# Patch embedding on one core: 19 products of 128 pixel rows for each half of a unit, where there were 21 of 112

## The chip, the cores and the metric

One core of one Trainium2 chip runs the whole model block in a single launch. The metric is device time in microseconds (us), the median of the runs shown. TensorE (PE) does the matrix products, PEld is its weight load, VectorE is DVE, ScalarE is ACT, GpSimd is POOL, and SyncE (SP) issues all DMA transfers.

## What is computed

64 images of 3 x 224 x 224 are cut into 8 x 8 patches of 28 x 28 pixels. Each patch is a row of 2352 numbers and is projected to 128 features. A class token goes in front and 128 text tokens behind, an attention over landmarks and a mixture of 8 experts (each with attention, a hidden layer of 512 and two norms) follow.

```python
patches = X.reshape(B, C, 8, 28, 8, 28).transpose(0, 2, 4, 1, 3, 5).reshape(B, 64, 2352)
tokens = jnp.einsum('bpi,hi->bph', patches, W) + b          # W: (128, 2352)
tokens = jnp.concatenate([cls, tokens], axis=1) * pos_embed
h = jnp.concatenate([tokens, text], axis=1)
h = h + attention(layernorm(h))
h = h + experts(layernorm(h))
```

All of it is in float32, but for some 16-bit operands in the experts' attention. The edit concerns the `einsum` in the second line.

## The kernel before

The 64 images go in 8 **units** of 8 images. A unit runs through 8 **bodies** e = 0 to 7, one for each expert, and each body has 17 **places** t = 0 to 16 at which a piece of other work is set between the expert's own instructions. Every engine has its own program, written out in the same order of bodies and places. Semaphores tie the engines together, so the order of each engine is fixed by the source. In body e, PE computes the attention weights and sums of expert e (`shifted_scores`, `weigh_values`: the first half of the body, up to place 8), the hidden layer of expert e - 1 and the score maxima of expert e + 1 (`first`, `second`, `maxima`: places 8 to 15). I call the two parts the softmax stage and the maxima stage.

Work of different units overlaps. While unit u runs its experts, the landmark attention of unit u + 1 is set between them in bodies 0 to 5, and the **patch embedding of unit u + 2** in bodies 6 and 7. Two shortened passes ahead of unit 0, called u = -2 (bodies 6 and 7 only) and u = -1, have no experts yet: there the same code stands with little around it. So the embedding runs eight times, for u = -2 to 5: twice before the experts start and six times between them.

A unit is embedded in two **halves** of 4 images, 4 x 64 = 256 columns. A half is a sum of `KJ` products into the PSUM tile `pL`; before, `KP` is 112 rows of pixels and `KJ` is 2352 / 112 = 21. `tokw` holds the weights, `patches` the pixels, with 3 slots of `PJ` = 7 products, each filled by one DMA (a part). Parts 0 to 2 are the first half, parts 3 to 5 the second, and part p lies in slot p % 3. `embed(c, k)` (L638 to L651) issues product k of the 42, which waits for its part where a part begins, and tells `embedded_part` or `embedded` where one ends. `landmarks` sets the products at their places:

```python
if c.unit(2) and e == 6:
    for k in range(KJ * t // TICKS, KJ * (t + 1) // TICKS):       # TICKS = 17
        embed(c, k)
if c.unit(2) and e == 7 and 4 <= t < 16:
    for k in range(KJ * (t - 4) // 12, KJ * (t - 3) // 12):
        embed(c, KJ + k)
```

When a half is done, DVE adds bias and position into `hA` (L1444, `embedded_half`), which frees `pL`.

SP issues the loads of the patches by `load_patches` (L359): the three parts of a first half in body 1, all at once; parts 3, 4 and 5 each when the products have released its slot, the first in body 6 once product 6 is done, the second at the end of body 6, the third in body 7 behind the other transfers of that body (`stack`, L378 to L392, which writes the operands of the next expert's attention to memory and reads them back, and `load_att`, L368). The very first three parts are loaded at the start (L342), behind `const` and `tokw` and ahead of `shared`, the text, `outw`, `hidb` and `hidw`.

Of the kernel before, what the change touches and what calls it, by code (L numbers as in the profile page):

```python
# [14 lines left out]
D = 128  # L15
H = 8
DH = D // H
NP = 64
# [16 lines left out]
NU = B // UB  # L35
# [7 lines left out]
FCH = F // D  # L43
KP = 112
KJ = 3 * 28 * 28 // KP
PJ = KJ // 3
SCALE = DH ** -0.5
# [39 lines left out]
def build(nc, x_in, xt_in, xr_in, const_in, shared_in, tokw_in, eatt_in, effn_in, outw_in, hidw_in, hidb_in, out):  # L87
    with ExitStack() as ctx:
# [8 lines left out]
        shared = sb("shared", [128, SW])  # L97
        tokw = sb("tokw", [KP, KJ, D])
        patches = sb("patches", [KP, 3, PJ, 4 * NP])
# [95 lines left out]
        pL = ctx.enter_context(nc.psum_tensor("pL", [128, 512], F32))  # L195
# [14 lines left out]
        s_patch = [sem(f"s_patch{i}") for i in range(3)]  # L210
# [127 lines left out]
        def _(sp):  # L338
            sp.dma_start(const[:, :], const_in).then_inc(s_const, 16)
            sp.dma_start(tokw[:, :, :], tokw_in).then_inc(s_tokw, 16)  # L340
            for part in range(3):
                sp.dma_start(patches[:, part], x_in[0, part]).then_inc(s_patch[part], 16)  # L342
            sp.dma_start(shared[:, :], shared_in).then_inc(s_shared, 16)
# [9 lines left out]
            def unit(c, bodies):  # L353
                def load_patches(part):
                    if c.static:
                        rows = x_in[c.u + 2, part]
                    else:
                        rows = x_in[bass.ds(c.u + 2, 1), part].rearrange("a p k c -> (a p) k c")
                    sp.dma_start(patches[:, part % 3], rows).then_inc(s_patch[part % 3], 16)  # L359

# [134 lines left out]
        def _(pe):  # L495
            mm = nc.tensor.matmul
# [140 lines left out]
            def embed(c, k):  # L637
                hf, j, part = k // KJ, k % KJ, k // PJ  # L638
                if k % PJ == 0:
                    pe.wait_ge(s_patch[part % 3], c.by(32) + 64 + (part // 3 + 1) * 16)  # L640
                if k == 0:
                    at_least(pe, ctx_ready, c.by(UB) + 2 * UB)
                    if c.static and c.u == -2:
                        pe.wait_ge(folded_ready, 4)
                if k == KJ:
                    pe.wait_ge(embeddings_ready, c.by(2) + 5)
                done = mm(pL[:, 0:4 * NP], tokw[:, j, :], patches[:, part % 3, k % PJ, :], start=(j == 0), stop=(j == KJ - 1))  # L647
                if j == KJ - 1:
                    done.then_inc(embedded, 1)
                if k % PJ == PJ - 1 and part < 2:  # L650
                    done.then_inc(embedded_part, 1)  # L651
# [351 lines left out]
            for r in range(2):  # L1003
                pe.wait_ge(s_hidw, 16 * (r + 1))
                hidw = g[:, :, :].rearrange("p c n -> p (c n)")
                for e in range(4):
                    for k in range(FCH):
                        at = e * (F + 1)
                        j = (4 * r + e) * FCH + k
# [777 lines left out]
```

## Time and profile before

| | |
|---|---|
| median of 3 runs | 2503.01 us (2500.06 to 2505.19) |
| profiled execution, its time | 2501.83 us |
| its span in the trace | 2500.0 us |
| PE / PEld / DVE / ACT / POOL busy | 89% / 68% / 61% / 58% / 15% |
| mean busy share of the 16 DMA engines | 41% |
| mean granted clock of PE | 0.967 of full speed |

All trace times are from that one execution, in us from the span's start. A product of float32 operands stands in the trace as two records of weight load and two of matmul, so that "x2" in the timeline is one product of the source and "x4" two. The records' durations overlap one another, since matmuls are pipelined. What a product costs is therefore read from the distance between the starts of instructions, not from its own duration. The clock of PE has two levels, 2.4 GHz (granted clock 1.00) and 1.2 GHz (0.50).

### The profile page before, as it was taken

The numbers are of one execution on the slowest core, as the hardware profiler recorded it, in microseconds if no ns is written. First come the engines' busy times: TensorE is split into PE (matmuls) and PEld (weight loads), VectorE is DVE, ScalarE is ACT, GpSimd is POOL, SyncE is SP. The second block draws the span as 40 slices with busy tenths as digits, with TensorE's granted clock in tenths as the row PEclk, the third lists the DMA queues.
The fourth block names the chain that finished last, engine by engine and source line by source line (L and its number), as shares of the span: only waits on it lengthen the run. The fifth ranks groups of instructions, "written<-read, shape, count | busy, mean of one in ns | idle before, by whom it ended". The sixth has DMA issues, their size and how long they took to land.

```text
span 2500.0 us, 62125 instructions
## 1 busy us (share of the span) xinstructions
PE 2217.7 (89%) x23744; PEld 1692.8 (68%) x23744; DVE 1530.5 (61%) x4075; ACT 1438.8 (58%) x2457; POOL 378.5 (15%) x332
## 2 busy tenths in 40 slices
PE   2756899999999899999999999999999999889986
PEld 2635667777777677777777777777777777667664
DVE  4143577556775577556775577656775567666652
ACT  0031377556665567556775577656675467656664
POOL 0020022111210122101220122101220112110101
PEclk9857999999999999999999999999999999999997
DMA  3302443445344444445444444444445334444441
GB/s 101 98 1 70 133 122 116 121 135 153 120 124 142 132 124 130 126 138 152 122 127 144 122 133 127 138 138 137 125 126 146 107 107 134 122 131 134 146 131 54
DMA packets 196043, 305.50 MB, mean 122 GB/s; under 512 B 19992, under 2 KB 139864, under 8 KB 195400
## 3 DMA queue, kind: packets, MB, share of 16 engines
q1 hardware_dynamic: 195768, 301.64, 41.1%
q8 instruction: 197, 3.23, 0.5%
q14 instruction: 78, 0.64, 0.1%
HBM read 202.78 MB, written 98.79 MB: 121 GB/s over the span
## 4 chain that ended last, share of the span: by engine, by line
PE 71%; ACT 11%; DVE 8%; issue 6%; DMA 3%; SPq 1%; POOL 0%; ACTq 0%; DVEq 0%; POOLq 0%
PE pB L631 11%; PE pA L627 10%; PE pA L500 7%; PE pB L500 7%; PE pS L550 7%; PE pL L647 6%; PE pC L585 4%; PE pL L673 4%; PE pA L505 4%; ACT pt L1026 3%; PE pS L572 3%; ACT r L1026 2%; DMA qd<-qh 1%; ACT L1229 1%; ACT kh L1026 1%
## 5 line engine op out<-in xcount | busy, mean ns | idle before, releaser
L1393 DVE TENSOR_REDUCE mx<-pS 70x4 f32<-70x280 f32 x1024 | 410.4, 441 | 197.9 <-PE pS L550 193.8
L1026 ACT ACTIVATE pt<-pS,lncount 70x560 f32<-70x560 f32 x512 | 369.4, 721 | 179.5 <-PE pS L572 176.7
L1026 ACT ACTIVATE g<-pA,bf1c 128x280 f32<-128x280 f32 x512 | 246.2, 493 | 367.4 <-PE pA L627 366.6
L631 PE MATMUL pB<-g,effn 128*128 128x280 f32 x1024 | 351.1, 434 | 5.1 <-ACT g L1026 3.0
L1405 DVE COPY cxd<-pC 128x140 f32<-128x140 f32 x512 | 154.2, 301 | 286.3 <-PE pC L585 282.4
L627 PE MATMUL pA<-y,effn 128*128 128x280 f32 x1024 | 319.2, 404 | 1.8 <-DVE y L1425 1.5
L550 PEld LDWEIGHTS pS<-ks,qs 127*70 127x70 f16 x4096 | 210.9, 115 | 84.2 <-DVE mx L1393 20.5
L550 PE MATMUL pS<-ks,qs 127*70 127x70 f16 x4096 | 241.5, 201 | 21.9 <-DMA qs<-qd 9.6
L572 PE MATMUL pS<-qs,ks 128*70 128x140 f16 x2048 | 214.8, 227 | 40.4 <-ACT pt L1026 37.0
L572 PEld LDWEIGHTS pS<-qs,ks 128*70 128x70 f16 x2048 | 161.7, 112 | 125.9 <-ACT pt L1026 62.3
L585 PE MATMUL pC<-pt,vtok 128*32 128x70 f32 x8192 | 231.9, 231 | 5.8 <-issue 1.7
L1276 POOL TENSOR_TENSOR r<-r,grow 128x560 f32<-128x560 f32 x64 | 88.0, 1375 | 891.1 <-ACT r L1026 891.1
L627 PEld LDWEIGHTS pA<-y,effn 128*128 128x128 f32 x1024 | 191.0, 190 | 46.6 <-issue 2.7
L585 PEld LDWEIGHTS pC<-pt,vtok 128*32 128x32 f32 x8192 | 144.4, 109 | 76.1 <-issue 32.7
L647 PE MATMUL pL<-patches,tokw 112*128 112x256 f32 x672 | 188.2, 398 | 1.1 <-DVE hA L1444 0.7
L631 PEld LDWEIGHTS pB<-g,effn 128*128 128x128 f32 x1024 | 159.5, 191 | 18.6 <-issue 7.3
L647 PEld LDWEIGHTS pL<-patches,tokw 112*128 112x128 f32 x672 | 124.1, 195 | 26.6 <-issue 1.5
L1271 POOL TENSOR_SCALAR chosen<-lms 112x320 bf16<-112x320 f32 x64 | 64.5, 1008 | 365.7 <-DVE lms L1464 365.7
L673 PE MATMUL pL<-klm,qxf 128*128 128x135 f32 x640 | 117.0, 317 | 0.0
L1284 POOL TENSOR_TENSOR acc<-acc,c 128x560 f32<-128x560 f32 x64 | 88.2, 1378 | 183.9 <-DVE c L1438 136.5
L1258 POOL TENSOR_TENSOR probs<-probs,rden 112x355 f32<-112x355 f32 x64 | 50.9, 796 | 367.3 <-DVE rden L1492 367.3
L1264 POOL TENSOR_TENSOR qxf<-const,qf 128x560 f32<-128x560 f32 x64 | 81.2, 1274 | 157.2 <-DVE qf L1588 157.2
(196 smaller groups left out, 3764.3 us busy)
## 6 DMA issues: line engine op xcount, KB each, us to landing
patches<-x_in SPq DMA_DIRECT2D x48, 784.0 KB, 6.6
sumsd<-cxd SPq DMA_DIRECT2D x64, 560.0 KB, 2.9
effn<-effn_in SPq DMA_DIRECT2D x64, 514.0 KB, 3.6
kd<-kh SPq DMA_DIRECT2D x192, 140.0 KB
qd<-qh SPq DMA_DIRECT2D x192, 140.0 KB
ks<-kd SPq DMA_DIRECT2D x64, 420.0 KB, 4.2
qs<-qd SPq DMA_DIRECT2D x128, 210.0 KB, 3.4
cx<-sumsd SPq DMA_DIRECT2D x64, 280.0 KB
```

The lines of the kernel that those rows point to most:

```text
L500: last = mm(psum[:, k, 0:HC], lhsT, halves(rhs)[:, k], start=start, stop=stop)
L505: last = mm(psum[0:NT, b // 4, (b % 4) * D:(b % 4 + 1) * D], x[:, tokens(b)], weight, start=True, stop=True)
L550: last = mm(pS[0:NT, hf, i * NT:(i + 1) * NT], qs[0:SHIFT, e % 2, h, tokens(b)], ks[0:SHIFT, e % 2, h // 2, tokens(b)], start=True, stop=True)
L572: last = mm(o, ks[0:KS, e % 2, p, tokens(b)], qs[0:KS, e % 2, 2 * p:2 * p + 2, tokens(b)], start=True, stop=True)
L585: last = mm(pC[s:s + 32, at:at + NT], vtok[e % 2][:, b * H + h, :], w, start=True, stop=True, tile_position=(0, s))
L627: mm(pA[:, hf, 0:HC], ef(f, "w1", k * D, (k + 1) * D), halves(x1[:, :])[:, hf], start=True, stop=True).then_inc(hidden_done, 1)
L631: last = mm(pB[:, hf, 0:HC], ef(f, "w2", k * D, (k + 1) * D), halves(g[:, k, :])[:, hf], start=(k == 0), stop=(k == FCH - 1), skip_group_c ...
L647: done = mm(pL[:, 0:4 * NP], tokw[:, j, :], patches[:, part % 3, k % PJ, :], start=(j == 0), stop=(j == KJ - 1))
L673: last = mm(pL[:, at:at + NTP + SEGS], qxf[:, b % 2, j * RP:j * RP + 128], klm[:, b, :], start=True, stop=True)
L1026: return nc.scalar.activation(out_, in_, f, **kw)
L1393: V.tensor_reduce(mx[:, b // 4, 4 * hf:4 * hf + 4, b % 4], pS[0:NT, hf, 0:HC].rearrange("p (h t) -> p h t", h=4), AX, ALU.max)\
L1405: V.tensor_copy(cxd[:, :, tokens(b)], pC[:, 0:2 * NT].rearrange("p (s t) -> p s t", s=2)).then_inc(sums_ready, 1)
```

## The change

`KP` becomes 128, so a half takes ceil(2352 / 128) = 19 products. 19 x 128 is 2432, and the 80 rows behind the last pixel are zeros, in the weights and in the pixels; the arrays are laid out so ahead of the launch. A half has parts of 7, 7 and 5 products. The weights in SBUF shrink from 21 to 19 blocks of 128 columns, the slots of the pixels keep their size. Names and conditions that counted k in parts of 7 now count j within its half.

```diff
-KP = 112
-KJ = 3 * 28 * 28 // KP
-PJ = KJ // 3
+KP = 128
+KJ = -(-3 * 28 * 28 // KP)
+PJ = -(-KJ // 3)
+PL = KJ - 2 * PJ
@@
             for part in range(3):
-                sp.dma_start(patches[:, part], x_in[0, part]).then_inc(s_patch[part], 16)
+                n = PL if part == 2 else PJ
+                sp.dma_start(patches[:, part, 0:n], x_in[0, part, :, 0:n]).then_inc(s_patch[part], 16)
@@
-                    sp.dma_start(patches[:, part % 3], rows).then_inc(s_patch[part % 3], 16)
+                    n = PL if part % 3 == 2 else PJ
+                    sp.dma_start(patches[:, part % 3, 0:n], rows[:, 0:n]).then_inc(s_patch[part % 3], 16)
@@
             def embed(c, k):
-                hf, j, part = k // KJ, k % KJ, k // PJ
-                if k % PJ == 0:
+                hf, j = k // KJ, k % KJ
+                part = 3 * hf + j // PJ
+                if j % PJ == 0:
                     pe.wait_ge(s_patch[part % 3], c.by(32) + 64 + (part // 3 + 1) * 16)
@@
-                done = mm(pL[:, 0:4 * NP], tokw[:, j, :], patches[:, part % 3, k % PJ, :], start=(j == 0), stop=(j == KJ - 1))
+                done = mm(pL[:, 0:4 * NP], tokw[:, j, :], patches[:, part % 3, j % PJ, :], start=(j == 0), stop=(j == KJ - 1))
                 if j == KJ - 1:
                     done.then_inc(embedded, 1)
-                if k % PJ == PJ - 1 and part < 2:
+                if j % PJ == PJ - 1 and part < 2:
                     done.then_inc(embedded_part, 1)
@@
-    tokw = np.ascontiguousarray(a["L0_tok_W"].T.reshape(KJ, KP, D).transpose(1, 0, 2))
+    pixels = 3 * 28 * 28
+    tokw = np.zeros((KJ * KP, D), f32)
+    tokw[0:pixels] = a["L0_tok_W"].T
+    tokw = np.ascontiguousarray(tokw.reshape(KJ, KP, D).transpose(1, 0, 2))
@@
+    x = np.concatenate([x, np.zeros((NU, 2, 3 * PJ * KP - pixels, 4 * NP), f32)], axis=2)
```

The loops over places are unchanged in text, but `KJ` in them is now 19. The order on PE between the experts differs at six places of each unit. The first is place 4 of body 6. PE before, in the softmax stage (`pS` scores, `pC` weighted sums, `pA<-r` the second variance of the norm, `pL<-patches` the embedding):

```order
L572 MATMUL pS<-qs,ks 70x140 x4
L585 MATMUL pC<-pt,vtok 32x70 x8
L647 MATMUL pL<-patches,tokw 128x256 x2
L500 MATMUL pA<-r,const 128x280 x2
L572 MATMUL pS<-qs,ks 70x140 x4
```

And PE there after the change:

```order
L577 MATMUL pS<-qs,ks 70x140 x4
L590 MATMUL pC<-pt,vtok 32x70 x8
L653 MATMUL pL<-patches,tokw 128x256
L505 MATMUL pA<-r,const 128x280 x2
L577 MATMUL pS<-qs,ks 70x140 x4
```

One product of the pair is gone; the same happens at place 12 of body 6 and at place 6 of body 7. The second place is the maxima stage of body 7, places 11 to 13, PE before (`pS<-ks,qs` maxima, `pB<-g` and `pA<-y` the hidden layer, L560 the transpose of the maxima):

```order
L647 MATMUL pL<-patches,tokw 128x256 x2
L550 MATMUL pS<-ks,qs 70x70 x8
L631 MATMUL pB<-g,effn 128x280
L627 MATMUL pA<-y,effn 128x280
L647 MATMUL pL<-patches,tokw 128x256
L550 MATMUL pS<-ks,qs 70x70 x8
L631 MATMUL pB<-g,effn 128x280
L627 MATMUL pA<-y,effn 128x280
L560 MATMUL pC<-const,mx 32x70
L647 MATMUL pL<-patches,tokw 128x256 x2
```

After the change:

```order
L653 MATMUL pL<-patches,tokw 128x256
L555 MATMUL pS<-ks,qs 70x70 x8
L636 MATMUL pB<-g,effn 128x280
L632 MATMUL pA<-y,effn 128x280
L653 MATMUL pL<-patches,tokw 128x256 x2
L555 MATMUL pS<-ks,qs 70x70 x8
L636 MATMUL pB<-g,effn 128x280
L632 MATMUL pA<-y,effn 128x280
L565 MATMUL pC<-const,mx 32x70
L653 MATMUL pL<-patches,tokw 128x256
```

Two, one, two products have become one, two, one. No place is left without a product that had one. On SP the order of transfers stays; the loads of patches change their shape. SP in body 7 before, from the second late part on:

```order
L359 DMA patches<-x_in 112x1792
L378 DMA kd<-kh 8x16x560
```

And after, where the third part of each half has 128x1280:

```order
L364 DMA patches<-x_in 128x1792
L383 DMA kd<-kh 8x16x560
```

Each of these loads has 128 rows now, and two in three keep their row length.

## Rows read from the trace of the kernel before

**Rows 1.** The page: busy time, share, count of each engine; the chain by engine.

```profile
PE 2217.7 (89%) x23744; PEld 1692.8 (68%) x23744; DVE 1530.5 (61%) x4075; ACT 1438.8 (58%) x2457; POOL 378.5 (15%) x332
...
PE 71%; ACT 11%; DVE 8%; issue 6%; DMA 3%; SPq 1%; POOL 0%; ACTq 0%; DVEq 0%; POOLq 0%
```

**Rows 2.** The page's costliest groups: busy us, mean ns, idle before.

```profile
L647 PE MATMUL pL<-patches,tokw 112*128 112x256 f32 x672 | 188.2, 398 | 1.1 <-DVE hA L1444 0.7
```

**Rows 3.** Timeline of PE, body 7, maxima stage: start, us, instructions, idle before.

```profile
1091.01 0.44 PE L550 MATMUL pS<-ks,qs 127*70 127x70 f16 x8
...
1092.30 1.03 PE L647 MATMUL pL<-patches,tokw 112*128 112x256 f32 x4
1093.17 0.44 PE L550 MATMUL pS<-ks,qs 127*70 127x70 f16 x8
...
1094.46 0.60 PE L647 MATMUL pL<-patches,tokw 112*128 112x256 f32 x2
1094.90 0.43 PE L550 MATMUL pS<-ks,qs 127*70 127x70 f16 x8
```

**Rows 4.** Timeline of all engines, body 6, softmax stage, places 4 and 5.

```profile
1042.40 0.72 ACT L1026 ACTIVATE pt<-pS,lncount 70x560 f32<-70x560 f32 x1 [1.29 <-PE pS L572]
...
1043.18 0.27 PEld L572 LDWEIGHTS pS<-qs,ks 128*70 128x70 f16 x4 [0.21 <-ACT pt L1026]
```

**Rows 5.** The same in body 7, place 6.

```profile
1081.85 0.71 ACT L1026 ACTIVATE r<-pA,epsc 128x560 f32<-128x560 f32 x1
...
1082.91 0.72 ACT L1026 ACTIVATE pt<-pS,lncount 70x560 f32<-70x560 f32 x1 [0.35 <-PE pS L572]
```

**Rows 6.** Timeline of PE and SP, pass u = -2: both halves, and loads from part 3.

```profile
77.17 11.32 PE L647 MATMUL pL<-patches,tokw 112*128 112x256 f32 x42 [0.45 <-DVE bf1c L1367]
...
82.47 17.27 SPq L359 DMA_DIRECT2D patches<-x_in  x6
...
89.16 9.30 PE L647 MATMUL pL<-patches,tokw 112*128 112x256 f32 x42 [0.67 <-DVE hA L1444]
```

**Rows 7.** Timeline of all engines, pass u = -1, bodies 6 and 7.

```profile
218.96 0.74 DVE L1624 COPY xn<-pA 128x560 f32<-128x560 f32 x1 [3.11 <-ACT rs L1026]
220.25 1.11 PE L500 MATMUL pA<-rs,const 128*128 128x280 f32 x4
...
243.68 0.69 PE L550 MATMUL pS<-ks,qs 127*70 127x70 f16 x8 [7.15 <-DMA qs<-qd]
```

**Rows 8.** The start: PE's first instruction, and DMA packets from 0 to 22 us.

```profile
20.16 0.77 PE L996 MATMUL pA<-const,cxd 128*128 128x128 f32 x2 [20.16 <-DMA cxd<-outw_in]
...
DMA packets 1371, 6.30 MB, mean 287 GB/s; under 512 B 411, under 2 KB 411, under 8 KB 1131
```

**Rows 9.** Loads of patches, us to landing, bodies 6 and 7; later transfers; their reader.

```profile
DMA to landing us min/median/max: 5.1/5.2/5.2
...
1079.04 0.82 SPq L392 DMA_DIRECT2D qs<-qd  x2
...
1085.58 0.46 PE L550 MATMUL pS<-ks,qs 127*70 127x70 f16 x8
...
qs<-qd SPq DMA_DIRECT2D x2, 210.0 KB, 3.6
```

**Rows 10.** Matmul groups of PE with 70 and with 128 rows: busy us, mean ns.

```profile
L872 PE MATMUL pB<-htok,textrow 70*128 70x128 f32 x128 | 17.6, 296 | 1.1 <-ACT htok L1026 1.1
L505 PE MATMUL pB<-shared,xn 128*70 128x128 f32 x128 | 17.4, 295 | 0.9 <-DVE klm L1592 0.9
```

**Rows 11.** Windows: stretch, busy us (count) of each engine, granted clock, DMA share, GB/s.

```profile
504.00:508.00 4.00, 3.87 (x12) 2.76 (x12) 0.82 (x2) 0.76 (x2) 0.00 (x0) 0.57 0.70 206
```

**Rows 12.** Timeline of PE where that fall begins.

```profile
504.13 1.90 PE L500 MATMUL pA<-z,const 128*128 128x280 f32 x4 [0.77 <-DVE gate L1502]
```

**Rows 13.** Timeline of SP's queue, body 1, behind the three parts of patches.

```profile
883.74 0.67 SPq L450 DMA_DIRECT2D cx<-sumsd  x1
...
887.89 0.33 SPq L401 DMA_DIRECT2D shiftd<-shift  x1
```

More of the change, by code:

```diff
@@ L1774 @@
     hidb = np.ascontiguousarray(a["L0_ffn_bf1"].reshape(E, FCH, D).transpose(2, 0, 1))
-    x = a["x"].reshape(NU, 2, 4, 3, 8, 28, 8, 28).transpose(0, 1, 3, 5, 7, 2, 4, 6).reshape(NU, 2, KJ, KP, 4 * NP)
+    x = a["x"].reshape(NU, 2, 4, 3, 8, 28, 8, 28).transpose(0, 1, 3, 5, 7, 2, 4, 6).reshape(NU, 2, pixels, 4 * NP)
+    x = np.concatenate([x, np.zeros((NU, 2, 3 * PJ * KP - pixels, 4 * NP), f32)], axis=2)
     arrays = dict(x_in=np.ascontiguousarray(x.reshape(NU, 6, PJ, KP, 4 * NP).transpose(0, 1, 3, 2, 4)), xt_in=np.ascontiguousarray(a["x_txt"].T),
```

## The prediction, written before the changed kernel ran

> **What bounds the kernel now.** I read the page first, for busy time and the chain that ended last. PE is busy 89% of the span, DVE 61%, ACT 58%, and PE holds 71% of the chain [rows 1]. A busy PE is not proof that PE is the limit, so the timeline of PE around the embedding came next. What the reader is to see there is that the starts follow one another without an idle note. In the maxima stage of body 7 the same group, the maxima (L550), starts at 1091.01, 1093.17 and 1094.90. The first interval holds two products of the embedding and takes 2.16 us, the second holds one and takes 1.73 us [rows 3]. The difference, **0.43 us for one product**, comes out in full, so in this stage the time of a place is PE's time. The page has 672 matmul records of the embedding, two to a product, so 336 products in 8 runs of 42, with 1.1 us of idle time ahead of all of them together [rows 2]. A second price comes from the pass u = -2, where a half stands alone: 21 products in 9.30 us, 0.443 us each [rows 6].
>
> **The product itself.** 42 products of a unit become 38, so 8 x 4 = 32 are gone, 24 of them between experts and 8 in the two passes ahead. Those that stay stream the same 256 columns but use 128 rows. No row shows a product of 256 columns at 128 rows. The nearest pair is two groups with 128 columns, one over 70 rows at a mean of 296 ns and one over 128 rows at 295 ns [rows 10]. From this I take the price of the additional 16 rows as nothing. As the other end I take a price in proportion to the rows, which is a rival below.
>
> The Trainium skill, "TensorE: Matmul & The Clock Gate", section "Part 1: The HAM clock gate", says that the throttled state is the default and that activity is what releases the throttle. A change that takes activity off PE could lower the clock by that rule; no row at these places bears on that, and the rival on the clock below is priced without it.
>
> **Six units between experts.** The order shows where the pairs became single products. *Body 6, place 4*, softmax stage. Behind it, the ACT operation for the weights (`pt`) at 1042.40 had waited 1.29 us for PE, so ACT has slack and follows PE by the full 0.43 [rows 4]. Then a place with one product is next: PE's weight load waits 0.21 us for ACT at 1043.18 [rows 4]. With one product the ring of PE scores, ACT weights, PE scores is just about as long as PE's own work. This wait exists already and does not grow, since both of its ends move. *Body 6, place 12*, maxima stage: 0.43 in full, by the interval above. *Body 7, place 6*, softmax stage: the next weights on ACT start at 1082.91 after a wait of 0.35 for PE, and ahead of them ACT is busy until 1081.85 + 0.71 = 1082.56 [rows 5]. So the gain is 0.35, and ACT is next to bind. *Body 7, places 11 to 13*: two, one, two products become one, two, one, net one product, 0.43, as each of these intervals has a measured counterpart with the new number of products [rows 3]. A unit gains 0.43 + 0.43 + 0.35 + 0.43 = 1.64 us, six units **9.84 us**.
>
> **Pass u = -2.** Nothing else runs here; PE goes from one half to the other over DVE's `hA` [rows 6]. Four products by 0.443 are 1.77 us. Against it stand the loads: part 3 is asked for when product 6 is done, which the edit does not move, while PE needs it two products earlier. Loads of this size take 5.2 us to land in a later unit [rows 9]. It is asked for at 82.47 and so lands near 87.7, and PE's second half starts at 89.16 [rows 6]. A transfer of 112 rows gives each of 16 DMA engines 7 rows and one of 128 gives it 8. If the landing time grows in that ratio it is 5.9, 0.7 more, and part 3 lands at 88.4; PE would want it at 89.16 - 2 x 0.443 = 88.3. Parts 4 and 5 are queued behind it and are later by as much or more. Between no wait and 0.7 I take 0.3, and **1.47 us** stay.
>
> The Trainium skill, "DMA: Bandwidth & Descriptors", section "Anatomy of one DMA — SWDGE (gpsimd) path", gives a fixed 2.0 us and 436 GB/s for a transfer. By it my estimate for 784 KB is 3.84 us and for 896 KB 4.10. That fit is for the other path of issue, and the measured 5.2 us [rows 9] does not bear it out; by its growth of 0.26 the sum would come out as good as unchanged, so the measurement decides.
>
> **Pass u = -1.** In body 6, five products stand between two steps of a norm, and four will. The norm's second product (L500) starts at 220.25, and DVE, on which it also depends, ends at 218.96 + 0.74 = 219.70 [rows 7]. With one product less PE would be there 0.43 earlier, at 219.82, and DVE's result is then 0.1 old: I take 0.35. The run of 12 becomes 11, 0.43. In body 7 the products up to place 7 are followed by a wait of 7.15 us for the transfer of `qs` [rows 7], so the one taken out there is worth nothing; of those behind it one net product goes, at a place where DVE's maxima are close to PE, between 0 and 0.43; I take 0.38, as PE still has two products at most places. Together **1.16 us**.
>
> **The start.** PE's first instruction waits until 20.16 us for `outw`, behind all earlier loads of SP [rows 8]. Weights and first pixels grow from 112 to 128 rows: 128 x 19 x 512 B against 112 x 21 x 512 B is 40 KB, and the pixels, twice that width, 80 KB. At 287 GB/s [rows 8] 120 KB take **0.43 us more**, on the path, as nothing else can start.
>
> **The later loads.** In body 1 three parts come at once, 80 KB more in all, 0.3 to 0.4 us. Behind them SP's read-back of the sums (L450) is issued at 883.74 and SP is next wanted at 887.89 [rows 13], which covers it. In body 7 the part ahead of `stack` delays the operands of the next expert. The last of them, `qs`, is issued at 1079.04 + 0.82 and takes 3.6 us, so it is there at 1083.5; PE reads it at 1085.58 [rows 9]. Slack 2.1 us; the change takes 0.35 of it on PE's side and at most 0.7 on the transfer's, and 1.0 is left. I cost these edits at nothing; without that cover each microsecond would come back six times.
>
> **Sum.** 9.84 + 1.47 + 1.16 - 0.43 = **12.0 us** faster. The profiled execution took 2501.83 and would take 2489.8; the median of the runs stands 1.2 above it, 2503.0, and gives **2491.0**.
>
> **The rivals.**
>
> *The rows cost.* If a product took time in proportion to its rows, 0.443 x 128/112 = 0.506, a half would take 19 x 0.506 = 9.62 instead of 9.30, 16 halves 5.1 us more, and with the start the time would be **2508.5**. It decides at 9.30 / 19 = 0.489 us per product, 10% more than now. Against it speaks that 70 and 128 rows cost the same [rows 10]; for it, that no row has exactly this shape. 3%. This is the case that ends slower.
>
> *ACT takes it back.* In the softmax stage the ring over ACT already binds where one product stands [rows 4]. If ACT sets the pace at both places, (0.43 + 0.35) x 6 = 4.7 us are lost and the time is **2495.7**. Against it: ACT's waits of 1.29 and 0.35 for PE [rows 4, 5]. 12%.
>
> *The operands come late.* If a load of 128 rows took 3 us longer instead of 0.7, the slack of 2.1 - 0.35 would be overrun by 1.25 in each of six units, 7.5 us, and the time is **2498.5**. For it: the pixels are the largest loads between experts and stand right ahead of `stack`. Against: nothing but the row count changes. 4%. Beyond 4 us it would cancel the gain.
>
> *The clock.* Between 504 and 508 us the granted clock was 0.57 (part of it at 1.2 GHz), after PE had waited 0.77 us for DVE [rows 11, 12]. Such a fall costs 4 x (1 - 0.57) = 1.7 us; what PE ran first in it is a step of 1.90 us [rows 12]. The change shifts everything behind it by some microseconds, so that falls can come or go. One or two of them, either way, are 3.4 us and belong to the range. One more in each of the six units is 10 us and leaves **2501.2**, no change. 4%.
>
> *It does not do what it says.* The order shows 38 products a unit and no other step moved, so I give this 1%, at 2503.
>
> **How the numbers follow.** The forecast with its own spread, 2487 to 2494, has 72%. Another 4% is for more gain than that, as when falls of the clock vanish. The predicted time is 2491.0. For the range I take 32 x 0.443 = 14.2 us and a clock better by one fall and a half as the low end, near 2486.5, and at the high end the rival on ACT with a fall more, 2497. Outside are the late operands, the clock, the rows and the null, about 12%, and I leave some for what I have not seen. A measurement of this kernel can tell about 0.2%, 5 us, from no change. Faster by more than that: the forecast, more gain, nearly all of the ACT rival, 0.87. Within it: late operands, clock and null, 0.09. Slower: the rows, and a heavier form of the other two, 0.04.
>
> **What would show it.** The page should have 608 records of the embedding with a mean near 398 ns and 128 rows. In the maxima stage every interval with one product should be 1.73 us and with two 2.16. At place 6 of body 7, ACT's wait of 0.35 should be gone. PE should start near 20.6 instead of 20.16. PE's waits for `qs` between experts should not grow. A product over 0.45 us, or a new wait for a DMA ahead of L550, would show the sum wrong; a mean granted clock off 0.967 by 0.002 or more would mean that part of the difference is the clock's.

## The result: 2481.6 us, faster than the range allowed

| | before | after |
|---|---|---|
| median (range) | 2503.1 us (2500.06 to 2505.19, 4 runs) | 2481.6 us (2478.2 to 2484.11, 4 runs) |
| ratio, 95% interval | | 0.9914 [0.9896, 0.9932] |
| profiled execution, its time / span | 2501.83 / 2500.0 us | 2479.38 / 2477.6 us |
| mean granted clock of PE | 0.967 | 0.969 |

The change takes off 21.5 us, not the 12.0 of the sum, and the result lies 4.9 us under the low end of the range. The sign was right, the size was not.

The page of the kernel after, lines as in [rows 1, 2]:

```profile
PE 2200.1 (89%) x23680; PEld 1676.6 (68%) x23680; DVE 1537.3 (62%) x4075; ACT 1436.8 (58%) x2457; POOL 378.6 (15%) x332
...
PE 71%; ACT 11%; DVE 8%; issue 6%; DMA 3%; SPq 1%; POOL 0%; DVEq 0%; ACTq 0%; POOLq 0%
...
L653 PE MATMUL pL<-patches,tokw 128*128 128x256 f32 x608 | 174.7, 401 | 1.1 <-DVE hA L1450 0.7
```

The embedding has 608 records with a mean of 401 ns, against 672 of 398 ns, and still 1.1 us of idle time ahead of all of them. That is what the prediction wanted to see. But DVE, whose work the diff does not touch, is busy 6.8 us longer (1537.3 against 1530.5). No term of the sum had this, and I come back to it.

**Where the 22.4 us of the two profiled executions lie.** I marked five points that exist in both programs: PE's first instruction, the first product on `onehot` (L727 before, L733 after) and the first one-row product on `sentinel` (L670, L676) in the pass u = -1, DVE's first `shift<-pC` (L1399, L1405), which closes that pass, and the end.

| stretch | before | after | difference | by the prediction |
|---|---|---|---|---|
| to PE's first instruction | 20.16 | 16.22 | -3.94 | +0.43 |
| to `onehot` (holds pass u = -2) | 82.25 | 81.43 | -0.82 | -1.47 |
| to `sentinel` | 16.98 | 12.71 | -4.27 | 0 |
| to the first `shift` (rest of u = -1) | 132.95 | 130.55 | -2.40 | -1.16 |
| to the end (holds the six units) | 2247.66 | 2236.69 | -10.97 | -9.84 |

Two lines stand out: the start, where even the sign was wrong, and 4.27 us in a stretch that the change does not touch. The experiments go after these two first.

### The profile page after: what moved, and what is told of

The parts are those of the page before. It is cut to its first block, busy times and chain, and to the rows that moved or that the text cites. A ratio compares the mean times of both kernels' runs of the same rounds, so it can differ in the third digit from the quotient of the medians.

```text
span 2477.6 us, 61997 instructions
## 1 busy us (share of the span) xinstructions
PE 2200.1 (89%) x23680; PEld 1676.6 (68%) x23680; DVE 1537.3 (62%) x4075; ACT 1436.8 (58%) x2457; POOL 378.6 (15%) x332
## 4 chain that ended last, share of the span: by engine, by line
PE 71%; ACT 11%; DVE 8%; issue 6%; DMA 3%; SPq 1%; POOL 0%; DVEq 0%; ACTq 0%; POOLq 0%
PE pB L636 11%; PE pA L632 10%; PE pB L505 7%; PE pA L505 7%; PE pS L555 7%; PE pL L653 6%; PE pC L590 4%; PE pL L679 4%; PE pA L510 4%; ACT pt L1032 3%; PE pS L577 3%; ACT r L1032 2%; DMA qd<-qh 1%; ACT kh L1032 1%; ACT L1235 1%
## 5 line engine op out<-in xcount | busy, mean ns | idle before, releaser
L1399 DVE TENSOR_REDUCE mx<-pS 70x4 f32<-70x280 f32 x1024 | 410.6, 441 | 192.1 <-PE pS L555 187.2
L555 PEld LDWEIGHTS pS<-ks,qs 127*70 127x70 f16 x4096 | 210.9, 115 | 86.1 <-DVE mx L1399 20.5
L555 PE MATMUL pS<-ks,qs 127*70 127x70 f16 x4096 | 241.7, 201 | 23.3 <-DMA qs<-qd 9.9
L653 PE MATMUL pL<-patches,tokw 128*128 128x256 f32 x608 | 174.7, 401 | 1.1 <-DVE hA L1450 0.7
L653 PEld LDWEIGHTS pL<-patches,tokw 128*128 128x128 f32 x608 | 112.4, 196 | 25.1 <-issue 1.6
L505 PE MATMUL pA<-z,const 128*128 128x280 f32 x256 | 79.4, 434 | 27.7 <-DVE lmv L1610 9.3
```

Of the source, the lines that this page charges most:

```text
L505: last = mm(psum[:, k, 0:HC], lhsT, halves(rhs)[:, k], start=start, stop=stop)
L555: last = mm(pS[0:NT, hf, i * NT:(i + 1) * NT], qs[0:SHIFT, e % 2, h, tokens(b)], ks[0:SHIFT, e % 2, h // 2, tokens(b)], start=True, stop=True)
L1399: V.tensor_reduce(mx[:, b // 4, 4 * hf:4 * hf + 4, b % 4], pS[0:NT, hf, 0:HC].rearrange("p (h t) -> p h t", h=4), AX, ALU.max)\
```

## The experiments

### Why the start is shorter

PE's first instruction after the change, as in [rows 8]:

```profile
16.22 0.77 PE L1002 MATMUL pA<-const,cxd 128*128 128x128 f32 x2 [16.22 <-DMA cxd<-outw_in]
```

It waits for the same transfer, `outw`, behind more bytes, and has it 3.94 us sooner. The view of DMA from 0 to 22 us, in 40 slices of 0.55 us, first of before:

```profile
GB/s 0 0 0 124 239 371 501 425 313 254 215 235 371 267 228 261 326 235 300 326 235 300 287 287 326 248 300 261 287 319 217 309 380 400 452 419 403 448 433 164
```

And of after:

```profile
GB/s 0 0 0 168 292 380 442 486 354 407 354 486 340 417 430 417 443 456 443 402 387 419 416 412 402 394 402 466 386 448 403 388 45 0 0 0 0 0 0 0
```

The reader should look at the shape, not at the mean. Before, the rate is some 280 GB/s from the tenth slice to the thirty-first and then jumps to over 400. The first part is `tokw` and the pixels, with 112 rows each; the second is `shared`, `outw` and `hidw`, with 128. After, it is near 400 all the way. The mean of 287 GB/s in [rows 8], which I used, hid two rates. The issues say the same: size, and us to landing. Before:

```profile
patches<-x_in SPq DMA_DIRECT2D x3, 784.0 KB, 12.7
tokw<-tokw_in SPq DMA_DIRECT2D x1, 1176.0 KB, 8.0
...
cxd<-outw_in SPq DMA_DIRECT2D x1, 520.0 KB, 15.7
```

After:

```profile
patches<-x_in SPq DMA_DIRECT2D x2, 896.0 KB, 9.0
tokw<-tokw_in SPq DMA_DIRECT2D x1, 1216.0 KB, 6.5
...
cxd<-outw_in SPq DMA_DIRECT2D x1, 520.0 KB, 11.9
```

`tokw` is 40 KB larger and lands 1.5 us sooner. In the records of single packets, a row of 7168 bytes of the pixels took 395 ns at the start with loads of 112 rows and 272 ns with 128 (medians), and 424 ns in the later loads of 112 rows. My theory: a load of all 128 rows moves each row faster. The rivals were that fewer products or longer rows do it, or the place of the bytes. The runs below separate these.

**All loads with 128 rows, 21 products over 112 of them:**

```diff
-        tokw = sb("tokw", [KP, KJ, D])
-        patches = sb("patches", [KP, 3, PJ, 4 * NP])
+        tokw = sb("tokw", [128, KJ, D])
+        patches = sb("patches", [128, 3, PJ, 4 * NP])
...
-        done = mm(pL[:, 0:4 * NP], tokw[:, j, :], patches[:, part % 3, k % PJ, :], ...)
+        done = mm(pL[:, 0:4 * NP], tokw[0:KP, j, :], patches[0:KP, part % 3, k % PJ, :], ...)
```

The 16 rows more are zeros, ahead of the launch.

> The kernel before with one part of the change alone: weights and pixels are loaded in 128 rows (16 of them zeros), and there are still 21 products of 112 rows for each half. Theory of the load rate: a row of 7168 bytes took 424 ns where a load has 112 rows and 272 ns where it has 128, so the first loads are over 3 us earlier although they carry 14% more bytes; PE's first instruction comes near 17 us instead of 20.16, and the time is 2496 to 2500, by how much the clock falls between 100 and 120 us as well. The same rate stands at all later loads of patches, which hide anyway. Theory that only the number of products matters: no earlier start and 2503, or 0.4 us later for the bytes.

Measured: 2498.45 us (2494.12 to 2500.06, 10 runs), ratio 0.998 [0.9967, 0.9993]. PE's first instruction stands at 17.18 us. That is 2.98 us under before with 0.52 MB more to move, so the row count of the load does this part, with the number of products unchanged.

**The same, with the products over all 128 rows:**

```diff
-        done = mm(pL[:, 0:4 * NP], tokw[0:KP, j, :], patches[0:KP, part % 3, k % PJ, :], ...)
+        done = mm(pL[:, 0:4 * NP], tokw[:, j, :], patches[:, part % 3, k % PJ, :], ...)
```

> As the run with loads of 128 rows and 21 products, but each product runs over all 128 rows. If rows are free: 0.43 us from place to place for one product as before, and the time of that run within 1 us. If a product costs in proportion to its rows: 0.49 us for one product and 5 to 10 us more (336 products by up to 0.063 = 21 us at the most, 16 halves of 21).

Measured: 2497.78 us (2495.47 to 2500.72, 10 runs) on the same chip, ratio 0.9977 [0.9967, 0.9987], start at 17.31. From 112 to 128 rows in 336 products nothing changes that can be measured, so the rows of a product are free here and the rival on the rows is gone.

**Only the start's loads with 128 rows**, the later ones with 112, all else as before:

```diff
-                    sp.dma_start(patches[:, part % 3], rows).then_inc(s_patch[part % 3], 16)
+                    sp.dma_start(patches[0:KP, part % 3], rows[0:KP]).then_inc(s_patch[part % 3], 16)
```

> The kernel before, with 21 products of 112 rows, where only the loads at the start have 128 rows and the later loads of pixels have 112. Theory: only the start is on the path, so this is the run with all loads at 128 rows again, 2498 to 2499; the packets of 7168 bytes take 272 ns at the start and near 424 ns later. If the later loads matter between experts, this is slower than that run by more than 2 us. The clock: if a fall between 100 and 110 us belongs to the 21 products, it is there again.

Measured: 2498.96 us (2493.5 to 2506.09, 10 runs), ratio 0.9995 [0.9983, 1.0007], start at 17.08. Inside one execution the packets took 272 ns in the start's loads and 420 ns in the later ones, of the same 7168 bytes. The trace is clear. The median is not: its interval goes from 4.3 us faster to 1.8 slower, which holds the 3.08 us of the start and also nothing.

**Ten more loads behind the end of the changed kernel**, each alone, with different rows:

```diff
+            for lo, n in ((0, 128), (0, 112), (16, 112), (0, 96), (32, 96), (0, 64), (0, 80), (0, 48), (0, 128), (0, 112)):
+                sp.dma_start(patches[lo:lo + n, 0], x_in[0, 0, lo:lo + n]).then_inc(s_try, 16)
+                done += 16
+                sp.wait_ge(s_try, done)
```

> The changed kernel, and behind its last store ten loads of pixels, one at a time, each of rows of 7168 bytes: 128, 112, 112 from partition 16 on, 96, 96 from partition 32 on, 64, 80, 48, 128 and 112 rows. It takes some 50 us longer for that. Theory one, fewer than 128 rows are slow since each DMA engine's rows no longer fall on partitions of its own: 112, 96 and 80 rows have packets of 400 ns or more, 128 has 272. Theory two, 112 is slow as 7 rows to an engine is odd, and 96 or 64 rows are as fast as 128. Theory three, the packets were slow because of the other traffic of the kernel: here nothing else runs and all are near 272 ns.

They stand in SP's timeline as one group:

```profile
2475.34 42.75 SPq L500 DMA_DIRECT2D patches<-x_in  x10
```

| rows | time of the transfer's packets, us | median packet, ns |
|---|---|---|
| 128 (twice) | 3.33, 3.23 | 272, 272 |
| 112 (twice) | 3.94, 3.90 | 393, 400 |
| 112 from row 16 | 3.71 | 386 |
| 96 | 3.52 | 435 |
| 96 from row 32 | 3.27 | 361 |
| 80 | 3.03 | 382 |
| 64 | 2.50 | 483 |
| 48 | 2.10 | 382 |

A load of 112 rows takes 0.6 us longer than one of 128, though it is 112 KB smaller. There is no step at some count: every load with under 128 rows has slower packets, from 361 to 483 ns. The source is the same tensor each time and nothing else runs, so neither the place of the bytes nor other traffic is needed for it: theories two and three are out. Theory one had the direction, but of the six loads with 112, 96 or 80 rows only two reached its 400 ns. Why a packet is slower stays open. The table also says where more rows stop paying: a load of 80, 64 or 48 rows is over sooner (3.03, 2.50, 2.10 us) than one of 128. This execution took 2525.36 us, a single run.

**The changed kernel, the start's loads cut in 112 and 16 rows.** This goes backwards from the change, with its very bytes and places:

```diff
-            sp.dma_start(tokw[:, :, :], tokw_in).then_inc(s_tokw, 16)
+            sp.dma_start(tokw[0:112], tokw_in[0:112]).then_inc(s_tokw, 16)
+            sp.dma_start(tokw[112:128], tokw_in[112:128]).then_inc(s_tokw, 16)
...
-                sp.dma_start(patches[:, part, 0:n], x_in[0, part, :, 0:n]).then_inc(s_patch[part], 16)
+                sp.dma_start(patches[0:112, part, 0:n], x_in[0, part, 0:112, 0:n]).then_inc(s_patch[part], 16)
+                sp.dma_start(patches[112:128, part, 0:n], x_in[0, part, 112:128, 0:n]).then_inc(s_shared, 16)
```

> The changed kernel, in which each of the first loads of weights and pixels (those that TensorE's first product waits for) is cut in two transfers, one of 112 rows and one of 16. Bytes, places and products are the changed kernel's. Theory (the start is earlier because a transfer of all 128 rows moves its rows faster: 272 ns for 7168 bytes against some 395): TensorE's first product moves from 16.2 us back to 20 to 21, and the median is 4 us over the changed kernel's on the same chip, about 2485.5. Rival (the start is earlier because of where the bytes lie or how they are grouped in products): the first product stays at 16.2 and the median at 2481.5.

Measured: 2489.01 us (2486.85 to 2492.67, 6 runs), ratio 0.9946 [0.9932, 0.9959], against 2481.94 for the changed kernel on the same chip. Its PE timeline and its issues of `tokw` (size, us to landing):

```profile
23.73 0.77 PE L1004 MATMUL pA<-const,cxd 128*128 128x128 f32 x2 [23.73 <-DMA cxd<-outw_in]
...
tokw<-tokw_in SPq DMA_DIRECT2D x1, 1064.0 KB, 8.3
...
tokw<-tokw_in SPq DMA_DIRECT2D x1, 152.0 KB, 9.5
```

The start is 7.4 us later and the median 7.1, so the start goes to the time nearly in full, and the same bytes in the same places are slow once the transfers are cut. The size was missed: I expected the 20 to 21 us of before, as if only the large pieces paid. But there are eight transfers now in place of four, and those of 16 rows have a cost of their own, which I had left out; this run does not part it from that of the 112 rows. The clean separation is that of the runs with 21 products above. Here it is the piece of `tokw` with 112 rows that speaks: 1064 KB land in 8.3 us, where the whole 1216 KB landed in 6.5.

A sentence of the Trainium skill bears on this, "SBUF — State Buffer", section "Door 1: The DMA port swizzle (why `[64,N]` ≈ `[32,N]`)": the rate of a DMA depends on how many of 16 ports its partitions reach, four neighbouring rows to a port. It gives no price for 112 rows, and by its table 112 rows from row 0 touch every port, so the count of ports alone would not slow them. The packets of 112 and of 96 rows here are slower all the same. The rule of the Trainium skill, "SBUF — State Buffer", section "The DMA setup-cost knee (why "@ 1 MiB" ≠ asymptote)", to use 128 partitions where a transfer is bound by DMA, is borne out against 112 rows: 3.33 us a load against 3.94.

### The half clock near 100 us

The stretch from `onehot` to `sentinel` was 4.27 us shorter after the change, though it holds no product of the embedding. Windows of before: stretch, us, busy time (count) of PE, PEld, DVE, ACT and POOL, granted clock, DMA share, GB/s:

```profile
103.00:106.00 3.00, 1.43 (x18) 1.10 (x18) 1.90 (x4) 0.65 (x1) 0.00 (x0) 0.86 1.03 275
106.00:109.00 3.00, 3.00 (x7) 2.20 (x8) 1.03 (x3) 0.00 (x0) 0.00 (x0) 0.50 0.95 247
109.00:112.00 3.00, 2.10 (x8) 1.28 (x7) 0.88 (x3) 0.00 (x0) 2.49 (x2) 0.50 0.12 30
112.00:115.00 3.00, 3.00 (x16) 3.00 (x16) 0.00 (x0) 0.22 (x1) 0.00 (x0) 0.50 0.00 0
```

And of after, where the same work is 5 to 9 us earlier:

```profile
100.00:103.00 3.00, 2.41 (x17) 1.88 (x17) 1.57 (x4) 0.00 (x0) 0.00 (x0) 1.00 0.62 245
103.00:106.00 3.00, 2.10 (x19) 1.86 (x18) 0.88 (x3) 0.00 (x0) 2.50 (x2) 1.00 0.00 0
106.00:109.00 3.00, 3.00 (x30) 3.00 (x28) 1.11 (x1) 1.02 (x1) 0.00 (x0) 1.00 0.00 0
```

Before, PE ran from about 105 to 115 us at 1.2 GHz, in steps with short idle times between small products. After, it ran there at 2.4. The first question was whether the earlier start caused this.

**The changed kernel with a later start**, by 1.6 MB of additional loads ahead of `outw`:

```diff
+            sp.dma_start(vtok[0][:, :, :].rearrange("p a d -> p (a d)")[:, 0:1792], x_in[0, 0].rearrange("k j c -> k (j c)")).then_inc(s_shared, 16)
+            sp.dma_start(vtok[1][:, :, :].rearrange("p a d -> p (a d)")[:, 0:1280], x_in[0, 1, :, 0:5].rearrange("k j c -> k (j c)")).then_inc(s_shared, 16)
```

> The changed kernel with 1.5 MB of needless loads at the start, read into buffers that are cleared afterwards, so that PE's first instruction comes near 20 us as before the change. If the early start only moves all that follows, the time is 2481.6 + 3.8 = 2485.4. If the clock that PE is granted between 100 and 120 us depends on when its thin stretch falls, the fall of 10 us at half clock can come back too and the time is up to 2490; the window from 95 to 125 us shows which.

Measured: 2484.1 us (2480.95 to 2488.02, 4 runs), ratio 0.9922 [0.9899, 0.9944]. PE starts at 20.33 and the stretch is again 12.71 us, with no half clock. So a start at 20 us is not enough to bring it back; one execution says no more.

**The changed kernel again, and 21 products of 128 rows again, on one chip:**

> The changed kernel, unaltered, for a second profile and a median on the same chip as the three others. Theory (the half-clock stretch near 100 us comes by chance of each execution): the stretch from L727's first to the first one-row sentinel has 12.7 to 17 us, not the same 12.71 again with certainty. Rival (it belongs to 19 products): 12.71 again, and no half clock. Median 2481 to 2482 by both.

> 21 products over all 128 rows, zeros behind the last pixels, as before, now on the same chip as the changed kernel. By the steps the changed kernel is earlier by six units of 1.5, two passes of 1.5 and 2.4, and 1 us of the start: 13.9, so 2495.5 here if the changed kernel has 2481.6. If clock falls add to it regularly, 16 us: 2497.8.

Measured: 2481.94 us (2476.37 to 2485.35, 5 runs) and 2498.43 us (2490.62 to 2502.64, 11 runs); ratios 0.9908 [0.9892, 0.9923] and 0.9978 [0.9967, 0.9989]. A window of the changed kernel in this second execution:

```profile
100.00:103.00 3.00, 2.99 (x14) 2.41 (x15) 0.37 (x3) 0.00 (x0) 0.00 (x0) 0.50 0.39 145
```

The half clock is there now, and the stretch has 15.10 us in place of 12.71, in the same kernel. With 19 products the stretch was 12.71, 12.71, 14.32, 15.10, 15.10, 15.10 and 14.16 in seven executions of kernels that differ in nothing there, and with 21 products it was 16.98, 14.32, 17.03, 14.29 and 16.88. The means are 14.2 and 15.9. More than half of the 4.27 us of my first comparison was the luck of two profiles.

The traces' record of the granted clock gives the length of the falls. In this stretch PE was at the lower level for 10.2, 3.4, 10.2, 3.4 and 10.2 us with 21 products, and for 0, 0, 3.4, 6.8, 6.8, 6.8 and 3.4 us with 19, in the order above. The means are 7.5 and 3.9 us; at half the speed the difference is worth 1.8 us, about all by which the stretch differs. The two sets overlap, so whether 19 products make these falls shorter is not shown.

The account, as means over one execution of each kernel: five with 21 products (four for the start with 128 rows) and six with 19 (without the run with ten more loads; four for the start, without the two whose start was altered, and four for the last line, without the two whose copy of `bars` was moved, below):

| stretch | 21 products | 19 products | difference |
|---|---|---|---|
| start, 112 rows / 128 rows | 20.16 / 17.22 | 16.36 | |
| to `onehot` | 82.57 | 80.74 | -1.83 |
| to `sentinel` | 15.9 | 14.0 | -1.9 |
| to the first `shift` | 132.69 | 130.75 | -1.94 |
| to the end | 2248.2 | 2236.3 | -11.9 |

With the 3.94 us of the start (20.16 to 16.22) it is 21.5 us, as the medians say. The medians of the last two kernels, 16.5 us apart, hold the same without the 128-row start: 0.99 of the start (17.32 against 16.33), 1.83, 1.94 and 9.06 of the units (below) are 13.8, and 2.7 are left. The falls near 100 us can have given 1.8 of them.

The last line is not the clock's. From the first `shift` to the end PE was at the lower level for 51.0 us on the mean of the five executions with 21 products and for 50.5 us on that of the four with 19, worth some 0.2 us. Of the 11.9 us, 9.06 are the steps of the six units and 0.4 is the end of pass u = -1, which falls behind this mark. The other 2.4 us stay open; 1.1 of them lie in the last two units, which embed nothing.

### The units between experts, and a wait that came

The maxima stage of body 7 after the change, the same group as in [rows 3]:

```profile
1070.22 0.44 PE L555 MATMUL pS<-ks,qs 127*70 127x70 f16 x8
...
1072.38 0.44 PE L555 MATMUL pS<-ks,qs 127*70 127x70 f16 x8
...
1074.10 0.44 PE L555 MATMUL pS<-ks,qs 127*70 127x70 f16 x8
```

The interval with two products is 2.16 us, with one 1.72, as forecast. From `shift` to `shift`, body by body, a unit gains 0.89 us in body 6, 0.19 in body 7 and 0.43 behind it, **1.51 us**, six units 9.06. Forecast were 1.64 and 9.84. Body 7's place 6 was priced at 0.35 and gave 0.19. All engines there, in the last unit after the change:

```profile
1911.38 0.27 PEld L577 LDWEIGHTS pS<-qs,ks 128*70 128x70 f16 x4 [0.20 <-ACT pt L1032]
...
1911.86 0.72 ACT L1032 ACTIVATE pt<-pS,lncount 70x560 f32<-70x560 f32 x1
...
1913.22 1.37 POOL L1282 TENSOR_TENSOR r<-r,grow 128x560 f32<-128x560 f32 x1 [27.73 <-ACT r L1032]
1913.27 1.43 DVE L1544 COPY ks<-bars 1x160 f16<-1x160 f16 x1
...
1914.81 0.43 PE L555 MATMUL pS<-ks,qs 127*70 127x70 f16 x8 [0.22 <-issue]
```

And the two rows before the change:

```profile
1934.69 0.26 DVE L1538 COPY ks<-bars 1x160 f16<-1x160 f16 x1
...
1935.07 1.38 POOL L1276 TENSOR_TENSOR r<-r,grow 128x560 f32<-128x560 f32 x1 [28.62 <-ACT r L1026]
```

The wait of 0.35 of ACT for PE is gone, as forecast [rows 5]. But the small copy of `bars`, 0.26 us before, takes 1.43 now. Before, it ended ahead of GpSimd's product `r<-r,grow`. Now GpSimd starts 0.05 us ahead of it, and the copy ends when GpSimd does, at 1914.70 against 1914.59. PE's maxima (L555) need the copied `ks`. All 16 copies of the kernel, min/median/max in ns, before and after:

```profile
L1538 DVE COPY ks<-bars x16: 250/255/1185, 237.6 to 2231.1; 1x160 f16<-1x160 f16 x16
```

```profile
L1544 DVE COPY ks<-bars x16: 250/254/1435, 227.8 to 2207.5; 1x160 f16<-1x160 f16 x16
```

Six of the sixteen, one in each unit that embeds, took 1.43 us. Their sum went from 5.0 to 12.1 us, which covers the 6.8 us that DVE is busier on the page. The Trainium skill, "SBUF — State Buffer", section "Who interferes with whom", says that VectorE's copies in a two-port mode and GpSimd hold one pair of ports exclusively, whoever is first, and that the other blocks until it is free. The 0.11 us between the two ends agree; that this copy runs in such a mode is not shown by itself.

**The copy at place 5 in place of 7:**

```diff
-                    elif t == 7:
+                    elif t == 5:
```

> The changed kernel with one step of VectorE moved: in body 7 the copy of the barred keys (160 elements, f16) stands at place 5 instead of place 7. Theory: that copy takes 1.43 us instead of 0.25 since GpSimd's addition of 1.37 us now starts 0.05 us ahead of it, and this holds the first maxima of the next expert back by 0.25 us in each unit. Then the copy takes 0.25 us at its new place and the step from body 7 to the next is 0.25 us shorter, 1.5 us in six units: 2480.1, which is less than the scatter between runs, so the trace decides. Rival: the first maxima wait for the transfer of their operands; then the copy is short and nothing else moves.

Measured: 2480.3 us (2474.77 to 2487.38, 4 runs), ratio 0.9908 [0.9877, 0.9939]. The copy in the trace, and all 16 of them:

```profile
1909.02 0.25 DVE L1544 COPY ks<-bars 1x160 f16<-1x160 f16 x1
```

```profile
L1544 DVE COPY ks<-bars x16: 251/255/256, 227.2 to 2204.8; 1x160 f16<-1x160 f16 x16
```

By the marks each unit is 0.25 to 0.27 us shorter, always between body 7 and the next, so 0.19 becomes 0.44, the full price of a product. It is more than the 0.35 at which the prediction had ACT bind. **The same again, beside the unaltered changed kernel:**

> The changed kernel with the copy of the bars one place earlier, on the same chip as the changed kernel. Theory (in each of six units the copy no longer meets GpSimd's product, 0.25 us): 1.5 us under the changed kernel's median. Rival (the 0.25 us is taken back by a wait elsewhere in the unit): no difference.

Measured: 2481.32 us (2477.83 to 2483.16, 5 runs), ratio 0.9907 [0.9892, 0.9921], against 2481.94. The step of 0.25 to 0.28 us stands in each unit of this trace too. The medians moved by 1.3 and 0.6 where 1.5 was expected; neither can be told from 1.5 or from 0. The collision and its price are shown by the traces, not by the medians.

### A version that beats both

The start waits for `outw`, which is queued behind 3.7 MB of weights and pixels that PE first reads 57 us later (73.17 us). **The changed kernel with `tokw` and the first pixels behind the other loads of the start:**

```diff
-            sp.dma_start(tokw[:, :, :], tokw_in).then_inc(s_tokw, 16)
-            for part in range(3):
-                n = PL if part == 2 else PJ
-                sp.dma_start(patches[:, part, 0:n], x_in[0, part, :, 0:n]).then_inc(s_patch[part], 16)
...
+                if r == 0:
+                    sp.dma_start(tokw[:, :, :], tokw_in).then_inc(s_tokw, 16)
+                    for part in range(3):
+                        n = PL if part == 2 else PJ
+                        sp.dma_start(patches[:, part, 0:n], x_in[0, part, :, 0:n]).then_inc(s_patch[part], 16)
```

> The changed kernel with another order of the first loads: constants, shared weights, text, outw, hidb and the first hidw ahead of the patch weights and pixels (3.6 MB), which nobody reads before 73 us. If the start is bound by the bytes ahead of outw and hidb and all later work follows it one to one, PE's first instruction comes near 7 us instead of 16.2 and the time is 2472, 9 us below the changed kernel. If something else holds VectorE's clearing of buffers, little changes: 2481.

Measured: 2474.78 us (2474.28 to 2476.21, 4 runs), ratio 0.9894 [0.9876, 0.9913].

```profile
7.36 0.76 PE L1003 MATMUL pA<-const,cxd 128*128 128x128 f32 x2 [7.36 <-DMA cxd<-outw_in]
```

8.86 us less at the start arrive as some 8.4 us at the first `shift` (232.5 against 240.91); behind it the clock fell more often than in the execution of the changed kernel (2240.2 us to the end against 2236.7), so the profiled pair shows 4.9. **Both edits together:**

> The run with the new order of the first loads, and the copy of the barred keys at place 5 of body 7 besides: 9 us and 1.5 us below the changed kernel, near 2471. If the two interact through the clock, the difference to the run with the first loads alone is lost in 2 to 3 us of scatter.

Measured: **2468.64 us** (2467.12 to 2473.8, 5 runs), ratio 0.9874 [0.9856, 0.9891], start at 7.63. It is 6.1 us under the kernel with the loads alone on the same chip, more than the 1.5 us that the copies explain. A part of the rest is the clock's luck: in the two profiled executions, 7.5 us apart, PE was at the lower level for 169.6 us without the moved copy and 156.4 us with it, worth 6.6 us, and over all runs the mean granted clocks are 0.9665 and 0.9676, worth 2.7 us. The last 2 us of the 6.1 are not explained.

## Why the prediction was wrong, point by point

**The start: the step that failed.** It said +0.43 us and the trace says -3.94. I took a growth in bytes, 120 KB, by the mean rate of 287 GB/s, and held that rate fixed while the change altered what sets it. The mean was over two rates. The GB/s by slices, which I had not looked at, shows 280 while loads of 112 rows run and over 400 with 128. The runs settle the sign: 128 rows in the loads alone bring 3.0 us at the start, 19 products in place of 21 another 0.9 (6.43 MB to move in place of 6.82), and the cut back to 112 and 16 costs 7.4. This is 4.4 us of the 9.5 that were missed.

**The later loads.** Costed at nothing, with a growth of up to 0.7 us in the landing. They did not grow. All 48 loads of 784 KB had a median of 6.6 us to landing; with 21 products and 128 rows all 48 of 896 KB had 6.4, 5.9 and 6.0 in three executions. (The page after the change has 5.2 for the 32 loads of 7 products, but 6.6 for the 16 of 5, which stand last.) Between experts nothing comes of it: where no fall of the clock lies in a unit, it takes 283.5 to 283.8 us with 21 products, whether its loads have 112 or 128 rows. The rival of late operands had the sign of its cause wrong.

**The clock.** Costed at nothing, with 3.4 us either way in the range. The sign that I had named for it came: a mean granted clock of 0.969 against 0.967. In the first pair all of that lies near 100 us, with 10.2 us at the lower level before and none after; behind it both executions have the same 102 us at that level up to the first `shift` and the same 50 us from there. On the means it is 1.8 us near 100 and 0.2 behind it. Whether 19 products make shorter falls near 100 us or twelve executions were too few I can't say.

**Six units.** 9.84 forecast, 9.06 measured. The price of 0.43 in the maxima stage and in body 6 was right to 0.02. In body 7 the row that I looked for as next to bind was ACT's, and it was right that ACT's wait vanished; the one that bound was DVE's copy behind GpSimd, 0.25 us a unit. I had asked who waits for PE, not which two engines would now meet that had missed each other by 0.12 us: the copy ended at 1934.95 and GpSimd began at 1935.07. The rival "ACT takes it back" had the right form, a sixth of its size (0.78 of 4.7 us), and the wrong engine.

**Pass u = -2.** 1.47 forecast, 1.83 on the mean, 0.82 in the first pair. The second half after the change, as in [rows 6]:

```profile
85.27 8.44 PE L653 MATMUL pL<-patches,tokw 128*128 128x256 f32 x38 [0.67 <-DVE hA L1450]
```

Nineteen products in 8.44 us are 0.444 each, and no wait for part 3 stands in it. The 0.3 us for a later landing were not needed: the loads of 7 products land in 4.5 us there, where they took 5.6.

The first half is another matter, and the prediction, which priced all four products by the second, did not see it. It took 11.99 us with 21 products (77.17 to 89.16, [rows 6]) and 12.10 with 19 (73.17 to 85.27), so the second half gained 0.86 us and the first nothing. Windows of before, in its first half:

```profile
77.00:81.00 4.00, 3.83 (x9) 3.15 (x10) 0.02 (x1) 0.00 (x0) 0.00 (x0) 1.00 0.00 0
81.00:85.00 4.00, 4.00 (x19) 3.47 (x19) 0.00 (x0) 0.00 (x0) 0.00 (x0) 1.00 0.39 106
```

PE ran 9 records in the first 4 us and 19 in the next, so it began at half its speed and a product cost 0.86 us. (The column of the granted clock says 1.00 all the same; the record of the clock begins only at 81.3 us, and the means of 0.967 and 0.969 hold nothing of the time ahead of it.) The full speed came 4.1 us into this half before and 6.1 after, and from 2.8 to 6.1 us in over twelve executions. That moved the first half between 10.50 and 12.10 us with 19 products and 11.79 and 12.52 with 21.

**Pass u = -1.** 1.16 forecast, 1.94 on the mean, 2.40 in the first pair. The body 7 product that I held for worthless was not: PE's wait for `qs` shrank with it.

```profile
232.58 0.69 PE L555 MATMUL pS<-ks,qs 127*70 127x70 f16 x8 [6.20 <-DMA qs<-qd]
```

It was 7.15 us [rows 7]. This wait scatters, though, at 7.13 and 4.61 with 21 products and 6.84 and 5.66 with 19, so no more than the sum of the pass is settled.

**The rows of a product.** Taken as free from a pair with 128 columns. Shown for 256 columns: 2497.78 against 2498.45 us on one chip, and 398 ns a record with 128 rows.

**The range.** Its low end counted the products at full price and one fall and a half less. No case had a term for a faster load, because I bounded the cost of the start's bytes from above only. A gain had not been excluded by any reason, and one line of the DMA view by slices would have raised the question.

## What to carry to other kernels

Pad a load of 112 rows to 128 where something waits for it: here 14% more bytes in a load landed earlier than without them, and ahead of PE's first instruction the difference came out in the time (7.4 us of start, 7.1 of median). By the table of single loads it is about even from 96 rows, and from 80 to 48 rows the padding would cost 0.2 to 1.2 us a load. A mean rate over a stretch says nothing of its parts, so look at GB/s by slices, beside the shape of what is moved in each, before a change of shape is priced. When an engine gets faster, look not only for who waits for it, but for two others that pass each other closely there: a small copy on DVE that now starts behind a long GpSimd product is as long as that product.

## What the runs showed of the hardware

- Loads from HBM to SBUF with rows of 7168 bytes: 272 ns a packet with 128 rows, 361 to 483 with 48 to 112. A load of 112 rows took 3.94 us, one of 128 rows 3.33. With row 16 or 32 as the first in place of row 0 the packets are 2 to 17% shorter, and still over 272.
- A product of 256 float32 columns costs the same over 112 and 128 rows, 0.443 and 0.444 us.
- A DVE copy of one row of 160 f16 took 1.43 us in place of 0.25 where a GpSimd product of 1.37 us had begun 0.05 us ahead of it.
- The granted clock near 100 us was at its lower level for 0 to 6.8 us in seven executions with 19 products and 3.4 to 10.2 us in five with 21, which moves its length from 12.71 to 15.10 us with 19 products and from 14.29 to 17.03 with 21. One pair of profiles is not enough to lay such a difference to a change.
- PE began the first half of pass u = -2 at half its speed (9 records in 4 us, then 19) and reached the full one 2.8 to 6.1 us into it, with no fall in the column of the granted clock.
